# A fused decoder layer on 8 cores: four work orders moved, and the output projection as plain float32 products

**Profiler page.** How to read it: one execution, slowest core, us unless ns; L and a number is a source line. 1 busy time by engine, 2 the same in 40 slices (tenths; PEclk the granted TensorE clock), 3 DMA queues, 4 the chain that set the end, 5 groups by cost and what they waited for, 6 DMA issues and landing times.

```text
span 188.4 us, 2869 instructions; the slowest of 8 cores (186.2 to 188.4 us)
## 1 busy us (share of the span) xinstructions
PE 167.4 (89%) x1039; PEld 135.0 (72%) x1039; DVE 126.0 (67%) x233; ACT 115.7 (61%) x196; POOL 69.1 (37%) x72
## 2 busy tenths in 40 slices
PE   7679999999999991999999973799999799798992
PEld 7669999778998780877789852678777455365660
DVE  1369799999331378767452665588897587778941
ACT  4355951645663733589148886488889586379730
POOL 3821495387602026440022600000003993269300
PEclk9999999999999997599999999699999969999999
DMA  6899899999999999878935833999504943000003
GB/s 134 232 306 316 284 248 275 240 280 240 300 337 332 324 208 220 216 178 269 334 162 143 272 145 112 217 284 323 189 0 128 240 166 111 0 0 3 0 0 97
DMA packets 12878, 37.06 MB, mean 197 GB/s; under 512 B 1976, under 2 KB 3776, under 8 KB 12864
## 3 DMA queue, kind: packets, MB, share of 16 engines
q1 hardware_dynamic: 12832, 36.88, 67.8%
q10 hardware_dynamic: 32, 0.00, 0.0%
HBM read 34.08 MB, written 0.47 MB: 183 GB/s over the span
## 4 chain that ended last, share of the span: by engine, by line
PE 64%; DVE 10%; ACT 8%; POOL 6%; issue 4%; DMA 4%; SPq 1%; POOLq 0%; DVEq 0%; ACTq 0%
PE psum L69 13%; PE psum L71 12%; PE psum L70 12%; PE psum L1311 5%; DMA w_raw<-in_w_split 4%; PE psum L1270 4%; PE psum L1410 4%; PE psum L1326 3%; ACT prob L676 3%; PE psum L1293 2%; PE psum L1188 2%; PE psum L1297 2%; PE psum L1403 2%; DVE small L921 1%; POOL cout L567 1%
## 5 line engine op out<-in xcount | busy, mean ns | idle before, releaser
L487 POOL TENSOR_TENSOR w_lo<-w_raw,w_hi 128x1024 fp32r<-128x1024 f32 (+1 forms) x9 | 21.8, 2424 | 57.8 <-ACT w_hi L586 57.8
L586 ACT ACTIVATE w_hi<-w_raw 128x1024 fp32r<-128x1024 f32 (+2 forms) x22 | 22.3, 1020 | 15.9 <-DMA w_raw<-in_w_split 15.8
L790 DVE TENSOR_TENSOR w_lo<-w_raw,w_hi 128x1024 fp32r<-128x1024 f32 (+1 forms) x13 | 20.2, 1555 | 12.6 <-ACT w_hi L586 12.5
L921 DVE TENSOR_REDUCE small<-psum 112x1 f32<-112x750 f32 x16 | 14.7, 935 | 6.5 <-PE psum L1297 6.3
L676 ACT ACTIVATE prob<-psum,small 112x750 f32<-112x750 f32 x16 | 14.2, 887 | 7.6 <-DVE small L921 7.3
L71 PE MATMUL psum<-xt_hi,w_lo 128*128 128x224 f32 x64 | 17.7, 276 | 0.0
L69 PE MATMUL psum<-xt_hi,w_hi 128*128 128x224 f32 x64 | 17.6, 276 | 0.0
L70 PE MATMUL psum<-xt_lo,w_hi 128*128 128x224 f32 x64 | 17.6, 274 | 0.0
L632 ACT ACTIVATE f_raw<-f_raw 128x1024 f32<-128x1024 f32 x16 | 16.8, 1051 | 0.1
L1311 PE MATMUL psum<-idn,prob 112*125 112x112 f32 x96 | 12.8, 284 | 2.6 <-ACT v_c L615 1.4
L1311 PEld LDWEIGHTS psum<-idn,prob 112*125 112x125 f32 x96 | 11.8, 195 | 3.8 <-ACT v_c L615 1.6
(11 more groups left out here) (179 smaller groups left out, 443.5 us busy)
## 6 DMA issues: line engine op xcount, KB each, us to landing
f_raw<-in_w_ffn SPq DMA_DIRECT2D x28, 512.0 KB, 8.5
w_raw<-in_w_split SPq DMA_DIRECT2D x19, 512.0 KB, 8.8
w_raw<-in_w_ffn SPq DMA_DIRECT2D x4, 512.0 KB, 9.8
tab<-in_xpos SPq DMA_DIRECT2D x2, 896.0 KB, 10.9
k_o<-k_e SPq DMA_DIRECT2D x8, 187.5 KB, 10.0
wq_f<-in_w_split SPq DMA_DIRECT2D x2, 512.0 KB, 8.3
dmat<-pw_scr SPq DMA_DIRECT2D x1, 784.0 KB, 10.3
w_raw<-in_w_split SPq DMA_DIRECT2D x2, 384.0 KB, 6.1
```

Of the source, the lines that this page charges most:

```text
L487: pool.tensor_tensor(flat(w_lo, n), flat(w_raw, n), raw(flat(w_hi, n)), ALU.subtract).then_inc(w_lo_pool, 1)
L586: act.activation(flat(w_hi, n), flat(w_raw, n), ACT.Copy).then_inc(w_hi_done, 1)
L790: dve.tensor_tensor(flat(w_lo, n), flat(w_raw, n), raw(flat(w_hi, n)), ALU.subtract).then_inc(w_lo_dve, 1)
L921: dve.tensor_reduce(negmax[:, t, h:h + 1], score_row(h, t), AX.X, ALU.max, negate=True).then_inc(max_done, 1)
```

**Old kernel.**

| | before |
|---|---|
| time, median of 3 | 192.29 us |
| profiled execution, its time / its span | 190.23 us / 188.4 us |
| TensorE busy | 167.4 us (89%) |
| VectorE busy | 126.0 us (67%) |
| ScalarE busy | 115.7 us (61%) |
| GpSimd busy | 69.1 us (37%) |
| chain that ended last | TensorE 64%, VectorE 10%, ScalarE 8%, GpSimd 6% |

**Task.**

```python
x = x + retention(layernorm(x), w_qkv, w_gated, w_proj, decay)        # 8 heads, causal decay, group norm, silu gate
x = x + cross_attention(layernorm(x), ctx, Wq, Wk, Wv, Wo, bo)
#   q, k, v = x @ Wq, ctx @ Wk, ctx @ Wv ; sim = q k^T / 8 ; out = softmax(sim) v ; out @ Wo + bo
x = x + ffn(layernorm(x), w1, b1, w2, b2, gamma, beta)
#   h = layernorm(x) * gamma + beta ; every linear: rows rounded to 8-bit integers by the row's max |.|,
#   weights to -1, 0, 1 by the mean |w| of the whole matrix ; exact gelu between the two
```

**Patch.**

- The output projection: `Wo` is no longer split, `on_hi` and `on_lo` are gone; 8 plain float32 products of 512 columns stand in place of 24 float32r ones, first those of tile 0, then those of tile 1, and they wait for `on_f` alone.
- The end of the cross stage: the turned reciprocals go ahead of the last half of the third output pair, on TensorE and on ScalarE. GpSimd adds `bo` after the last `on_f`.
- The cross stage's start: VectorE takes the first row maxima between the parts of `q_split`, and the maximum of (1, 1) before its first rounding; the last value product goes before the scores of (0, 1), with its bank changed.
- Scans and signs: all 16 scans go before the first exps, the signs start one head earlier. GpSimd rounds the pieces in another order.
- The retention stage: the second value product of the context goes after the last scores; ScalarE splits pieces 16 to 19 ahead of the first `normalise`; the low parts of pieces 18 and 19 change engines. Two feed-forward loads go before those of `Wq`.

```diff
-Q_ON_POOL = Q_ORDER[7:]
-LO_ON_POOL = (3, 5, 9, 11, 13, 15, 17, 19, 23)
-SPLIT = [n for n, p in enumerate(PIECES) if p[0] != "wq"]
+Q_ON_POOL = (11, 12, 13, 14, 7, 8, 9, 10, 15)
+LO_ON_POOL = (3, 5, 9, 11, 13, 15, 17, 18)
+SPLIT = [n for n, p in enumerate(PIECES) if p[0] not in ("wq", "wo")]
...
-        MIX = [..., ("b", 0), ("s", 4), ("b", 1), ("s", 5), ("s", 6), ("s", 7),
+        MIX = [..., ("b", 0), ("s", 4), ("s", 5), ("s", 6), ("s", 7), ("b", 1),
...
-        VALUES_BANK = 5
+        VALUES_BANK = 4
...
# ScalarE, retention stage
-   (w, 14), (f, 1), (w, 15), (silu, 3), (f, 2), (bv_copy, 0), (w, 16), (f, 3),
-   (bv_copy, 1), (w, 17), (f, 4), (normalise, 0), (w, 18), (f, 5),
-   (g_split, 0), (bv_copy, 2), (g_split, 1), (w, 19), (bv_copy, 3), (normalise, 1), (table, ACT.Exp), (f, 6), (g_split, 2), (g_split, 3),
-   (f, 7), (f, 8))
+   (w, 14), (f, 1), (w, 15), (silu, 3), (f, 2), (w, 16), (w, 17), (bv_copy, 0), (f, 3),
+   (w, 18), (f, 4), (w, 19), (normalise, 0), (bv_copy, 1),
+   (g_split, 0), (g_split, 1), (f, 5), (bv_copy, 2), (normalise, 1), (bv_copy, 3), (table, ACT.Exp), (f, 6), (g_split, 2), (g_split, 3),
+   (f, 7), (f, 8), (f, 9), (f, 10))
...
# ScalarE, cross stage
             exp(0, 0)
             exp(1, 0)
+            bv_copy(NST - 1)
             exp(0, 1)
-            bv_copy(NST - 1)
-            f(14)
...
-                if h == 1:
-                    f(15)
-                elif h < 6:
-                    f_sign(h - 2)
-                else:
-                    w_split_hi(h + 16)
-                    f_sign(h - 2)
+                if h < 5:
+                    f_sign(h - 1)
                 if h in (4, 6):
                     o_copy(h // 2 - 2)
+                if h >= 5:
+                    f_sign(h - 1)
             pt_copy(H - 1)
-            f_sign(6)
-            o_copy(KC - 2)
             for t in range(NT):
                 act.wait_ge(r_full, t + 1)
                 act.activation(r_b[:, :, t * TT:(t + 1) * TT], ...)
-            for n, (a, b) in enumerate(ON_CUTS):
-                act.wait_ge(on_f, n + 1)
-                act.activation(on_hi[:, a:b, :], o_f[:, a:b, :], ACT.Copy).then_inc(on_hi_done, 1)
+            o_copy(KC - 2)
...
# VectorE
-            q_split(0)
-            q_split(1)
+            q_split(0, (0, 1))
             row_max(0, 0)
+            q_split(1, (0,))
             row_max(1, 0)
+            q_split(1, (1,))
             row_max(0, 1)
...
# TensorE
-            for t, pairs in ((0, (0, 1, 2)), (1, (0,)), (0, (3,)), (1, (1, 2, 3))):
+            for t, pairs in ((0, (0, 1, 2, 3)), (1, (0, 1, 2, 3))):
...
-                    m = mm3(pe, P[:TT, t, :], on_hi[:, c, tile], on_lo[:, c, tile], hi[:, c % 2, :], lo[:, c % 2, :], c == 0, c == KC - 1)
+                    m = pe.matmul(P[:TT, t, :], o_f[:, c, tile], view(w_raw, p)[:, c % 2, :], start=c == 0, stop=c == KC - 1)
```

More of the change, by code:

```diff
@@ L136, in build @@
         on_kv = region(3 * KC * SC * 4,
-                       [("on_hi", [128, KC, T], F32R), ("on_lo", [128, KC, T], F32R), ("b2_b", [TT, D], F32),
+                       [("b2_b", [TT, D], F32),
                         ("gam_b", [TT, D], F32), ("bet_b", [TT, D], F32), ("bo_b", [TT, D], F32),
@@ L140, in build @@
                        [("k_e", [128, KC, SC], F32R), ("k_o", [128, KC, SC], F32R), ("k_lo", [128, KC, SC], F32R)])
-        on_hi, on_lo, b2_b, gam_b, bet_b, bo_b = (on_kv[n] for n in ("on_hi", "on_lo", "b2_b", "gam_b", "bet_b", "bo_b"))
+        b2_b, gam_b, bet_b, bo_b = (on_kv[n] for n in ("b2_b", "gam_b", "bet_b", "bo_b"))
         r_x, r_b = on_kv["r_x"], on_kv["r_b"]
@@ L224, in build @@
             "sc_full", "max_done", "exp_done", "pt_full", "pt_act", "pt_dve", "o_full", "o_copied"))
-        (r_inv, r_exp, r_full, r_done, on_f, on_hi_done, on_lo_done, z_full, x2_done) = (sem(n) for n in (
-            "r_inv", "r_exp", "r_full", "r_done", "on_f", "on_hi_done", "on_lo_done", "z_full", "x2_done"))
+        (r_inv, r_exp, r_full, r_done, on_f, z_full, x2_done) = (sem(n) for n in (
+            "r_inv", "r_exp", "r_full", "r_done", "on_f", "z_full", "x2_done"))
         (f_const, f_bias, f_vec0, f_vec1, f_var0, f_var1, f_rstd0, f_rstd1, f_eps0, f_eps1, f_res) = (sem(n) for n in (
@@ L240, in build @@
         K_HALF = (slice(0, 376), slice(376, SC))
-        MIX = [("g", 0), ("g", 1), ("s", 0), ("s", 1), ("g", 2), ("s", 2), ("g", 3), ("s", 3), ("b", 0), ("s", 4), ("b", 1), ("s", 5), ("s", 6), ("s", 7),
+        MIX = [("g", 0), ("g", 1), ("s", 0), ("s", 1), ("g", 2), ("s", 2), ("g", 3), ("s", 3), ("b", 0), ("s", 4), ("s", 5), ("s", 6), ("s", 7), ("b", 1),
                ("t", 0), ("t", 1), ("b", 2), ("b", 3), ("t", 2), ("t", 3), ("b", 4), ("b", 5)]
-        VALUES_BANK = 5
+        VALUES_BANK = 4
         Y_BANK, YT_BANK = (0, 2), (1, 3)
@@ L288, in mix_free @@
             if (kind, i) == ("b", NST - 1):
-                return b_q_lo, 2 * NT
+                return b_q_lo, NT
             if at < 4:
@@ L358, in prob_bank @@
         def prob_bank(h, g):
-            return (0, 4, 5)[g] if h == 0 else 4 + g
+            return (0, 5, 4)[g] if h == 0 else 4 + g
         block = stack.enter_context(nc.Block())
@@ L428, in _ @@
                     sp.dma_start(raw(k_o[half, c, :]), raw(k_e[DK:2 * DK, c, :])).then_inc(k_turn, 16)
+            for n in (NF - 1, NF):
+                load_ffn(n)
             sp.wait_ge(s_mul, H)
@@ L434, in _ @@
                 sp.dma_start(raw(k_e[DK:2 * DK, c, :]), raw(k_e[0:DK, c, :])).then_inc(k_dup, 16)
-            for n in range(NF - 1, 2 * NF):
+            for n in range(NF + 1, 2 * NF):
                 load_ffn(n)
@@ L509, in _ @@
             pool.memset(raw(q_z[:, :, :, :]), 0.0).then_inc(q_zero, 1)
-            for n in (13, 15):
+            for n in (13, 15, 17, 18):
                 w_split_lo(n)
@@ L518, in _ @@
                 pool.tensor_tensor(gn_rs[:, g], gn_ve[:, g], mhalf[:TT, 0:8].rearrange("p (t h) -> p t h", t=2), ALU.pow).then_inc(gn_rstd, 1)
-                w_split_lo(17 + 2 * g)
             for t in range(NT):
@@ L542, in _ @@
             pool.memset(raw(b1_row), 0.0).then_inc(b1_zero, 1)
-            w_split_lo(23)
-            for i in Q_ON_POOL[:3]:
+            for i in Q_ON_POOL[:4]:
                 f_quant(i)
+            f_quant(Q_ON_POOL[4])
             pool.wait_ge(bo_in, 16)
+            pool.wait_ge(on_f, len(ON_CUTS))
             for t in range(NT):
@@ L550, in _ @@
                 pool.tensor_tensor(xs[:, t, :], x1[:, t, :], bo_b[:, :], ALU.add).then_inc(b_xbias, 1)
-            f_quant(Q_ON_POOL[3])
-            f_quant(Q_ON_POOL[4])
+            f_quant(Q_ON_POOL[5])
+            f_quant(Q_ON_POOL[6])
             for t in range(NT):
@@ L561, in _ @@
             pool.wait_ge(f_vec[1], 8)
-            for i in Q_ON_POOL[5:]:
+            for i in Q_ON_POOL[7:]:
                 f_quant(i)
@@ L655, in _ @@
                      (qk_copy, 2), (w, 9), (qk_copy, 3), (w, 10), (v_copy, 0), (w, 11), (v_copy, 1), (w, 12), (v_copy, 2),
-                     (v_copy, 3), (w, 13), (silu, 0), (silu, 1), (f, 0), (silu, 2), (w, 14), (f, 1), (w, 15), (silu, 3), (f, 2), (bv_copy, 0), (w, 16), (f, 3),
-                     (bv_copy, 1), (w, 17), (f, 4), (normalise, 0), (w, 18), (f, 5),
-                     (g_split, 0), (bv_copy, 2), (g_split, 1), (w, 19), (bv_copy, 3), (normalise, 1), (table, ACT.Exp), (f, 6), (g_split, 2), (g_split, 3),
-                     (f, 7), (f, 8))
+                     (v_copy, 3), (w, 13), (silu, 0), (silu, 1), (f, 0), (silu, 2), (w, 14), (f, 1), (w, 15), (silu, 3), (f, 2), (w, 16), (w, 17), (bv_copy, 0), (f, 3),
+                     (w, 18), (f, 4), (w, 19), (normalise, 0), (bv_copy, 1),
+                     (g_split, 0), (g_split, 1), (f, 5), (bv_copy, 2), (normalise, 1), (bv_copy, 3), (table, ACT.Exp), (f, 6), (g_split, 2), (g_split, 3),
+                     (f, 7), (f, 8), (f, 9), (f, 10))
             def y_copy(t):
@@ L689, in _ @@
             bv_copy(NST - 2)
-            f(9)
+            f(11)
             y_copy(1)
-            f(10)
+            f(12)
+            f(13)
             q_split(0)
-            f(11)
-            f(12)
+            f(14)
             q_split(1)
-            f(13)
+            f(15)
             exp(0, 0)
             exp(1, 0)
+            bv_copy(NST - 1)
             exp(0, 1)
-            bv_copy(NST - 1)
-            f(14)
             for h in range(1, H):
@@ L888, in _ @@
                     w_split_lo(14 if h == 1 else 16)
+                if h == H - 1:
+                    w_split_lo(19)
                 if h == 5:
@@ L893, in _ @@
             in_order((normalise, 0), (head_stats, 4), (head_stats, 5), (head_stats, 6), (head_stats, 7), (head_vars, 1), (g_gate, 0), (g_gate, 1),
-                     (g_split, 0), (g_split, 1), (normalise, 1), (w_split_lo, 18), (g_gate, 2), (g_gate, 3), (g_split, 2), (g_split, 3))
```

(30 more changed lines are left out.)

**Forecast.** It took the kernel as bound by TensorE's order of work and its waits at three joints. Gains of 0.5, 1.7 and 3.1 us sum to 5.3 us, less 0.8 us: 187.8 us predicted, range 184.6 to 191.5 us.

**After the run.** Change in run time: +3.2%.

| | before | after |
|---|---|---|
| time, median | 192.32 us (191.35 to 206.0, 4 runs) | 197.99 us (197.77 to 198.39, 4 runs) |
| ratio after / before | | 1.0321, 95% interval 1.0244 to 1.0398 |
| profiled execution, time / span | 190.23 / 188.4 us | 197.93 / 196.1 us |
| spans of the eight cores | 186.2 to 188.4 us | 175.1 to 196.1 us |

What follows compares the result with a forecast made beforehand.

Steps and rivals of the forecast that it cites:

- half clock at the plain products: Output projection: plain products, still more TensorE work, run at half clock; with ScalarE held at loads, about 195 us; slower 0.08.
- End of the retention stage: Before the first turned heads: moving a value product fills part of TensorE's 4.08 us idle; counted as 0.5 us.
- the moved value product (2 us): End of retention: nine matmuls placed behind the last scores fill part of TensorE's idle gap; could give 2 us.
- late loads: Before `normalise`: ScalarE must finish pieces 16 to 19 first, and their loads may come late; gain counted as 0.5 us.
- Start of the cross stage: Before the weight sums: VectorE's rounding (0.66 us) and the last scans (1.05 us) leave the chain; 1.7 us.
- End of the cross stage: Output projection to feed-forward start: nothing split, outputs ready in time; feed-forward starts at 159.3 instead of 162.44 us, 3.1 us.
- Eight plain products: Output projection: plain float32 products of 512 columns taken at 0.9 us each, 7.2 us in all, 1.9 us less.
- The 17 idle products: Behind the output projection: 3.84 us of products that now set the feed-forward start themselves, at 159.3 us.
- steps that do not move along: Feed-forward part: steps such as late loads and signs keep their times; 0.8 us taken off the gain.

**Why the prediction was wrong.**

**The main cause of the recorded slowdown is the lowered clock of some cores, not the change.** The step that failed is one that the prediction took for granted: its sum carried the clock of the kernel before over to the changed one and put the risk of another clock at nothing, but for half clock at the plain products. In every launch of the measured 197.99 us two or four cores had a mean granted clock of 0.84 to 0.85 and took 195.5 to 196.6 us. In the profiled one they ran at 0.81 from about 17 us to 177 us. The other cores of the same launches took 174.1 to 183.7 us, against 186.2 to 188.4 us for the kernel before. TensorE's instructions are the same in both kernels until about 62 us, long after the clock fell.

Two comparisons on one chip each bear it out. On one, the unaltered changed kernel took 183.45 us with no core lowered, while the kernel before had lowered cores in 5 of 7 launches and a median of 206.77 us; its two launches without them took 190.46 and 191.74 us, so the change saves 4 to 5%. On another, four cores were lowered in all launches of both kernels, with 188.26 against 199.17 us. In the set of the recorded result the kernel before was launched once and took 206.0 us; the clocks of its cores are not on record. What came was another level than half clock, and it went with the chip and the launch. What decides whether a launch is lowered stays open: all launches of the changed kernel were in one set, none in a second, all in a third.

**The sign of the change's own effect was right, its size was not.** The prediction summed 5.3 us, less 0.8 us. Cores at full clock went from 187.5 us to 177.7 us in the median, 9.8 us. With no core lowered the device time was 180.9 to 184.4 us on one chip, still below the predicted range of 184.6 to 191.5 us. Step by step, on one core:

- *End of the retention stage, counted as 0.5 us: measured 6.4 us at its end, of which 2.7 us were left at the first cross scores.* This is the term that was most mis-sized. The step weighed the moved value product (2 us) against late loads and left out two things. The first is the clock. In the kernel before, TensorE idled 4.08 us and then ran at 0.52 of its clock, near 1.2 GHz. Without the gap it stayed at 1.00; 4.4 us were gained at the first turned heads and 2.0 us more by the first weight sums (91.55 to 85.13 us). The second is GpSimd. One short VectorE instruction of the normalisation took 2.30 us beside a GpSimd split of 2.36 us, and 0.17 us once that split was done elsewhere, on every core. With the value product alone put back, an idle time of 2.54 us returned, the clock fell to 0.72 in the 6 us behind it, and the second turned heads came 4.5 us later, which leaves 1.9 us to the other moves of this stage. The feared late load came, with a wait of ScalarE of 1.4 us for the last piece, and cost nothing, as the normalisation waited 2.0 us longer for VectorE.
- *A cost that the prediction did not have: 3.7 us lost ahead of and in the queries.* Two scans now stood ahead of the copy that the queries wait for. ScalarE waited for a feed-forward piece, up to 7.18 us, and TensorE idled up to 2.96 us. On the core read here it idled 1.82 us, and the clock behind that fell to 0.57, so that the queries took 1.7 us longer. With the scans behind the copy no core waited there and the median core took 176.1 instead of 177.7 us; the device time was 181.36 us against 183.45 us on another chip, with launches that overlap.
- *Start of the cross stage, counted as 1.7 us: measured 3.3 us.* The mechanism was right. The sum took the length of one scan and one rounding from the chain, where the whole wait of TensorE for the last scan, 2.98 us, was the term to take. With the last two scans alone put back TensorE waited 2.39 us again, the median core took 179.1 us and the kernel 185.17 us.
- *End of the cross stage, counted as 3.1 us: measured 3.2 us (6.0 to 9.2 us), by another mechanism than the one predicted.* The number came right by luck. Of it, 0.8 us came before the end of the cross outputs and 2.2 us in the projection (9.1 to 6.9 us). Eight plain products cost 0.87 us each, 6.96 us in all, as estimated (0.9 us). But the step credited the new form. With the split form put back into the new orders the 24 products took 5.65 us, without a wait and at full clock, and the kernel took 182.86 us. The form cost 1.3 us of TensorE time. The gain came from the new orders: with them VectorE and ScalarE had the operands ready when TensorE got there. Which order did it is not separated. The reciprocals were turned and copied ahead of the last twelve cross outputs, and GpSimd worked beside VectorE less, whose first two multiplications took 1.08 instead of 1.79 us. The old 9.1 us had been a gap, waits, and products at 0.52 to 0.63 of the clock; on a core that kept its clock they were 7.5 us. The 17 idle products only partly set the feed-forward start: the wait behind them shrank from 0.67 to 0.56 us on this core and vanished on the other three at full clock.
- *0.8 us taken off for steps that do not move along: measured none at the end.* The feed-forward part moved along whole (9.2 us at its start, 9.6 us at its end).

The Trainium skill, page "FP8 and Floating Point Precision", section "TensorE Precision Notes", puts true float32 at four passes through the array. The trace roughly agrees: 0.87 us for 512 columns, against 0.23 us from start to start of the float32r products of 512 columns, is a factor of 3.7. Three float32r products, 0.70 us, are cheaper than one plain one.

**What to carry to other kernels.**

Before a difference of a few per cent is explained, look at the span and clock of every core, and compare kernels on one chip and cores of like clock: even on one chip one kernel had lowered cores in 5 of 7 launches and the other in none of 4. A median over executions of different chips can turn 4 to 5% faster into 3% slower. Price a gap on TensorE with what the clock does behind it, and take the whole wait, not the length of the instruction that ended it. Look whether a short VectorE instruction that takes long has a GpSimd instruction beside it. When form and order change together, try the old form in the new order: here order was the gain and form a small loss. An instruction that waits for a load on an engine that works in order holds up everything behind it.

**What had not been expected of the hardware.**

- A third granted clock, 0.81, held from about 17 us to 177 us on two cores of a die while the other two stayed at 0.99 to 1.00. Cores so held took 196 us instead of about 177 us, and in the kernel before 203 to 207 us instead of 187.5 us.
- On one chip the four cores of one die had mean clocks of 0.89 to 0.93 in 22 of 22 launches. In the profiled one the clock was 0.81 from 20 to 50 us, 1.00 from 60 to 80 us, and lowered again later.
- A VectorE instruction on 112x8 values took 2.30 us while GpSimd worked on 128x1024 values, and 0.17 us without that, on all eight cores either way.
- The same idle time can cost one core its clock and another not: behind 2.53 us of it in one launch six of eight cores fell, to 0.72 over 6 us on one of them, and two kept 1.00.
- The cores end further apart in the changed kernel (4.7 to 8.5 us in a launch, 2.7 and 3.9 us before on the same chip). In the profiled execution there some waited up to 2.96 us ahead of the queries and others not at all; the slowest core gains less than the median one.
